# Counting the mask row in an early turn of the projections instead of a late one

## The edit

The row of the mask is loaded behind the fifth pair of x in the queue that SyncE issues, ahead of the last three pairs of x and of all context. The byte row is cleared first of all on VectorE, with a semaphore of its own, and the wait of the later transfers for `zero_ready` stays. VectorE counts in turn -1, between the statistics of the fourth pair (`stats(3)`) and the first sums of squares (`squares(0)`), and no longer at the end of turn 4. The instructions of the count are the same.

```diff
-            for n in range(2, XP):
+            for n in range(2, 5):
+                sp.dma_start(xs[:, 2 * n:2 * n + 2, :], xt[:, 2 * n:2 * n + 2, :]).then_inc(d_x[n], 16)
+            sp.wait_ge(s["row_zero"], 1)
+            for n in range(CFULL):
+                sp.dma_start(mu8[64:65, n * 2 * P:(n + 1) * 2 * P], mask[:, S2 - (n + 1) * 2 * P:S2 - n * 2 * P]).then_inc(s["mask_in"], 16)
+            sp.dma_start(mu8[64:65, CFULL * 2 * P:CFULL * 2 * P + CREST], mask[:, 0:CREST]).then_inc(s["mask_in"], 16)
+            for n in range(5, XP):
                 sp.dma_start(xs[:, 2 * n:2 * n + 2, :], xt[:, 2 * n:2 * n + 2, :]).then_inc(d_x[n], 16)
...
             sp.wait_ge(s["zero_ready"], 1)
-            for n in range(CFULL):
-                sp.dma_start(mu8[64:65, n * 2 * P:(n + 1) * 2 * P], mask[:, S2 - (n + 1) * 2 * P:S2 - n * 2 * P]).then_inc(s["mask_in"], 16)
-            sp.dma_start(mu8[64:65, CFULL * 2 * P:CFULL * 2 * P + CREST], mask[:, 0:CREST]).then_inc(s["mask_in"], 16)
             sp.dma_start(xs[0:CREST, T + 2 * CFULL, :], crow[0:CREST, :]).then_inc(d_c[CFULL], 16)
...
+            e.memset(mu8[64:65, :], 0).then_inc(s["row_zero"], 1)
             e.memset(xs[:, T + 2 * CFULL:NT, :], 0.0)
-            e.memset(mcol[:, :], 0)
-            e.memset(mu8[64:65, :], 0).then_inc(s["zero_ready"], 1)
+            e.memset(mcol[:, :], 0).then_inc(s["zero_ready"], 1)
...
                 if a:
                     stats(i + 4)
+                if isinstance(i, int) and i == -1:
+                    count_context()
                 if f:
                     finish(i - 1, f)
                 if e_:
...
                     gamma_product()
-                if isinstance(i, int) and i == XP - 4:
-                    count_context()
                 if isinstance(i, int) and i == XP - 2:
                     key_bias()
```

More of the change, by code:

```diff
@@ L222, in xattn_ffn @@
         probh = arena[:, 0:QUAD * 2 * CHUNK].bitcast(BF16).rearrange("p (k e c two) -> p k e c two", k=QUAD, e=2, two=2)[:, :, :, :, 1]
-        names = """ln_in w_norm w_rest w_values w_proj mask_in w_ffn pairs_in ident_ready consts zero_ready count_step
+        names = """ln_in w_norm w_rest w_values w_proj mask_in row_zero w_ffn pairs_in ident_ready consts zero_ready count_step
             count_ready scale_ready limit_ready max_ps max_step max_taken qst_ready kq_ready shift_col shift_ps
```

## The program it belongs to

```python
valid   = arange(1601) < lenS2               # lenS2 between 1201 and 1601
mask    = logical_not(valid)                 # (1, 1601): True where a context row takes part

lat = _layernorm(x)                          # then, inside the attention:
xn  = layernorm(ctx_1024, ln_x_g, ln_x_b)
ln  = layernorm(lat, ln_l_g, ln_l_b)
q   = ln @ W_q
k, v = concatenate([xn @ W_kv, ln @ W_kv])   # context keys and latent keys
qn  = rmsnorm(q, q_gamma) * SCALE
kn  = rmsnorm(k, k_gamma)
sim = where(full_mask, qn @ kn.T, -big)      # latent keys are always in
x   = x + softmax(sim) @ v @ W_out + b_out
x   = x + ffn(_layernorm(x))                 # two products with ternary weights, a conv of 3 taps, silu
```

## Where the time went without the edit

| | |
|---|---|
| time, median of 3 runs | 446.03 us (445.86 to 446.63) |
| the profiled execution: its own time, its span | 446.62 us, 444.8 us |
| busy, share of the span | PE 92%, DVE 86%, ACT 70%, POOL 19% |
| chain that ended last, share of the span | PE 46%, DVE 32%, ACT 13%, issue 6%, DMA 3% |
| page's DMA issues: `xs<-in_x`, 256 KB each | 6.7 us from issue to landing |
| page's DMA issues: `xs<-in_ctx`, 256 KB each | 7.4 us from issue to landing |

### Profiler output for the unedited kernel

How to read it: one execution, slowest core, us unless ns; L and a number is a source line. 1 busy time by engine, 2 the same in 40 slices (tenths; PEclk the granted TensorE clock), 3 DMA queues, 4 the chain that set the end, 5 groups by cost and what they waited for, 6 DMA issues and landing times.

```text
span 444.8 us, 14226 instructions
## 1 busy us (share of the span) xinstructions
PE 409.3 (92%) x5918; PEld 277.0 (62%) x5918; DVE 383.0 (86%) x615; ACT 310.9 (70%) x360; POOL 84.6 (19%) x119
## 2 busy tenths in 40 slices
PE   1999987699999999999999999999999986899976
PEld 1666655366667666676676666666666653576764
DVE  4489999998978879879889879889879899999995
ACT  2456766475797867667666766756756677999985
POOL 2175555670000120010111000102001010212110
PEclk9999999999999999999999999999999996999999
DMA  7700020611111111111211201201111000000102
GB/s 224 209 1 1 1 72 1 214 39 49 62 41 46 62 38 50 61 39 46 65 38 38 74 29 47 67 32 50 38 37 50 3 1 4 0 26 24 49 25 72
DMA packets 27587, 22.52 MB, mean 51 GB/s; under 512 B 7232, under 2 KB 27268, under 8 KB 27524
## 3 DMA queue, kind: packets, MB, share of 16 engines
q1 hardware_dynamic: 26112, 21.59, 15.1%
q10 hardware_dynamic: 1412, 0.01, 0.2%
HBM read 6.91 MB, written 2.10 MB: 20 GB/s over the span
## 4 chain that ended last, share of the span: by engine, by line
PE 46%; DVE 32%; ACT 13%; issue 6%; DMA 3%; ACTq 0%; SPq 0%; POOL 0%; DVEq 0%; POOLq 0%
DVE arena L715 17%; PE sc L1623 10%; PE heads L1640 5%; ACT arena L1262 4%; PE heads L1641 4%; PE heads L1642 4%; PE heads L1449 3%; PE sc L1729 3%; ACT qq L1340 2%; PE by L1528 2%; PE sc L1460 2%; DMA kst<-kk 2%; ACT qq L1348 2%; ACT kk L1329 1%; ACT kk L1318 1%
## 5 line engine op out<-in xcount | busy, mean ns | idle before, releaser
L1262 ACT ACTIVATE arena<-sc,kb 128x1024 f32<-128x1024 f32 x160 | 169.9, 1113 | 77.0 <-PE sc L1623 77.0
L715 DVE SCALAR_TENSOR_TENSOR arena<-arena 128x1024 bf16<-128x1024 f32 x160 | 192.4, 1233 | 31.7 <-ACT arena L1262 31.6
L1640 PEld LDWEIGHTS heads<-v,arena 128*128 128x128 bf16 x1280 | 117.0, 97 | 41.3 <-issue 26.7
L1640 PE MATMUL heads<-v,arena 128*128 128x65 f16 x1280 | 130.9, 194 | 5.0 <-DVE arena L715 3.1
L1641 PE MATMUL heads<-v,arena 128*128 128x64 f16 x1280 | 129.9, 195 | 0.0
L1642 PE MATMUL heads<-v,arena 128*128 128x65 f16 x1280 | 129.3, 192 | 0.0
L1623 PE MATMUL sc<-qs,kst 64*128 64x512 f16 x960 | 118.0, 378 | 3.7 <-DVE kk L657 1.6
L1641 PEld LDWEIGHTS heads<-v,arena 128*128 128x128 bf16 x1280 | 118.8, 97 | 0.1
L1642 PEld LDWEIGHTS heads<-v,arena 128*128 128x128 bf16 x1280 | 118.8, 99 | 0.0
L1623 PEld LDWEIGHTS sc<-qs,kst 64*128 64x128 f16 x960 | 40.0, 94 | 49.6 <-issue 5.0
L493 POOL TENSOR_TENSOR ss<-ss,halves 128x16 f32<-128x16 f32 (+1 forms) x10 | 27.4, 2739 | 24.5 <-DVE ss L635 24.5
(11 more groups left out here) (213 smaller groups left out, 604.6 us busy)
## 6 DMA issues: line engine op xcount, KB each, us to landing
kst<-kk SPq DMA_DIRECT2D x80, 128.0 KB, 2.0
xs<-in_x SPq DMA_DIRECT2D x8, 256.0 KB, 6.7
qs<-qq SPq DMA_DIRECT2D x16, 128.0 KB, 2.0
out<-cbuf SPq DMA_DIRECT2D x7, 256.0 KB, 2.1
xs<-in_ctx SPq DMA_DIRECT2D x6, 256.0 KB, 7.4
xs<-in_L_ffn_w SPq DMA_DIRECT2D x1, 1024.0 KB, 5.7
cbuf<-in_L_ffn_w SPq DMA_DIRECT2D x1, 1024.0 KB, 8.3
arena<-in_L_xattn_W_kv SPq DMA_DIRECT2D x2, 256.0 KB, 4.7
```

What stands on the lines that cost most here:

```text
L715: e.scalar_tensor_tensor(out=rest[:, j, :, :], in0=prob[:, j, :, :], scalar=SHRINK, in1=probh[:, j, :, :], op0=ALU.mult, op1=ALU.subtract) ...
L1262: a_.activation(prob[:, j, :, :], sc[(j + 1) % 2][:, :, :], ACT.Exp, bias=kb[:, bass.ds(i * QUAD + j, 1)]).then_inc(exp_done[j], 1)
L1640: t_.matmul(o, hi, row[:, 0:OW], start=first and sub == 0, stop=False, skip_group_check=True)
```

## Timing with the edit

About level: a run takes 0.46% less time than it did.

The changed kernel takes 444.38 us (median of 8 executions, 443.41 to 445.29) against 445.97 us (8 executions, 445.77 to 447.33) before the change: ratio 0.9954, 95% interval 0.9940 to 0.9969. It is faster by about 0.46%. In a later session the same pair gave 0.9941 (0.9920 to 0.9962): medians of 444.21 us (five executions) and 446.82 us (22), a gain of 2.6 us. The profiled execution took 445.12 us, with a span of 443.3 us.

What follows compares the result with a forecast made beforehand. TensorE was taken to bound the kernel to about 50 us, then VectorE into attention. Removing the count brings 2.86 us, TensorE hands a little back, leaving 2.6: 446.0 - 2.6 = 443.4 us, between 442.7 and 444.8.

Steps and rivals of the forecast that it cites:

- What bounds the kernel there: Up to about 50 us TensorE, then VectorE almost without a hole into attention; count on that chain, removal worth 2.86 us.
- What TensorE gives back: Turn behind the old count: products run to 61.97 us regardless, transposes only about 0.8 us earlier; 2.6 of 2.86 us left.
- The new place is free: Count at 17.2 us, before the first sums of squares: 2.85 us fit VectorE's 3.43 us wait for ScalarE, 0.5 us over.
- The mask in time: Mask's seven transfers move from 11.9 to about 6 us of the queue and land by about 15 us, before the count.
- The strongest way to a slower kernel: Mask lands near 22 us or later, early pipeline waits 2 to 4 us, gain eaten: 446.5 us; slower given 0.04.
- The size of the whole: Whole kernel: 446.0 - 2.6 = 443.4 us, between 442.7 and 444.8; faster given 0.87.

## Afterwards

### Why the prediction was right, and where its sum was off

**What bounds the kernel there: right for the kernel before.** The forecast held that from about 50 us to the start of attention VectorE's program order sets the end, and that the count of the mask row stood in that order. From TensorE's second pair of projections to the issue of the feed-forward weights, the old order takes 58.43 us and the new one 55.87 us. With only the load of the mask moved and the count left late, it is 58.42 us. So the main cause of the measured gain is that 2.85 us of VectorE's work left a place where the engine had no idle time and went to one where it waited 3.43 us for ScalarE; that is worth 2.56 us.

In the changed kernel the chain of waits passes from TensorE to VectorE only at 62 us, and not at 50. There TensorE and ScalarE decide when VectorE's next low part of the keys begins. That is why not all of the 2.86 us came, and it means that still less work for VectorE between 50 and 62 us should bring nothing more; no run tests that.

**What TensorE gives back: right.** The forecast took 2.86 us for the instructions removed and left 2.6 us, since TensorE's products of the next turn end when they end. Measured are 2.56 us: 2.66 us up to the low part of the keys of the second turn behind the old place, and 0.10 us less by the end of the projections, so what followed did not move with it quite unchanged. The transposes that had waited 0.63 us for VectorE now follow with no idle time at 61.22 us, and that low part of the keys starts at 62.92 us instead of 66.17 us; 0.59 us of this is an earlier start of the pipeline. Without that it would be 63.51 us, where 63.5 us was forecast.

**The new place is free: right, and with more room than was said.** The forecast saw 0.5 us over. In three profiles of kernels with the single count and the early load, the first sums of squares still waited 0.21, 0.30 and 0.88 us for ScalarE. With the count left out altogether the same stretch takes 55.88 us, as with it. With the mask's reduction done twice the sums of squares come 2.0 us later, TensorE waits 1.04 us, and the stretch grows by 1.28 us. So VectorE's own idle time is not the whole slack: about 1 us more lies between the sums of squares and the first product on TensorE that needs VectorE behind them. Measured from TensorE's second pair, one kernel had them 1.0 us later and lost 0.10 us, the other 2.2 us later and lost 1.28 us.

**The mask in time: right; what the early load is worth stays open.** The forecast had it landing by about 15 us; all that is shown is that the count at 17.01 us had no wait for it. The strongest way to a slower kernel, a mask landing near 22 us that stalls the early pipeline and takes the gain, did not come about even with the load left behind all pairs: there the count waited 2.05 us, until 19.19 us, the stretch was 0.10 us longer, and the kernel took 444.81 us against 446.82 us of the kernel before in the same session. But in that profile TensorE came to its second pair 1 us later than in the changed kernel's, which covered most of the delay. In an execution that starts early the same landing should cost about 1 us, an estimate from the two slacks above.

**The size of the whole: off by 1 us in the first session and not in the second.** The forecast was 443.4 us, 2.6 us less than before; the measured median is 444.38 us, 1.6 us less. In a later session the medians are 444.21 and 446.82 us, again 2.6 us apart. The intervals of the two gains are 1.4 to 2.7 us and 1.7 to 3.6 us, and both hold the forecast, the first one barely. So part of how close the number came, or how far it was off, is chance.

The term that was left out of the sum is the clock: the forecast let everything behind the projections move with them unchanged. In the profiled execution of the changed kernel TensorE's granted clock fell to 0.50 (1.2 GHz) from a little after 85 us to 89 us, behind 13 us in which it was busy 7.4 us. The stretch from the weights to GpSimd's first copy of a finished row block took 74.53 us. In a second profile of the same program the clock stayed at 1.00 there and the stretch took 73.08 us; in the kernel before it was 73.28 us. The drop costs about 1.4 us where it falls (1.0 to 1.5 us against all seven profiles without it). Executions with a mean clock under 0.990 were three of the eight in the first session, and without them the mean is 444.02 us instead of 444.42. So the early drop accounts for about 0.4 us of the missing 1 us, if it is what lowered their clock, and for the other 0.6 us no cause is shown.

A second drop, that begins between 367 and 371 us and ends by 378 us, is in every profile. The stretch that holds it, from the first copy to GpSimd's first scale of the feed-forward part, took 227.23 and 228.02 us in two executions of the same kernel. The profile without the early drop has a span of 441.2 us, 3.6 us below that of the kernel before: 2.55 us in the stretch of the moved count, 0.49 us of an earlier start, 0.40 us in the stretch with the second drop, and 0.20 us in the stretch between, for which no cause is shown.

The page "TensorE: Matmul & The Clock Gate" of the Trainium skill says, under "What's actually happening", that the array is at half rate by default, that activity releases it, and that the moment of the change varies from run to run as it doesn't follow the kernel's start. The two levels and the variation between executions agree with the traces: the same program shows 0.50 in the 89th microsecond in one execution and 1.00 in the other.

**What stays open.** Low mean clocks, under 0.990, came in 11 of 33 executions of the kernels whose count stands early (without the one with extra products), and in 1 of 48 of those whose count stands late (the kernel before and the one with only the load moved). That suggests that the shifted schedule meets the drop more often. High mean clocks, 0.995 and more, came more often too, in 12 of 33 against 9 of 48, so a shorter second drop may be more frequent as well. The mean over all is 0.9915 against 0.9927. A drop of 4 us lowers the mean clock by about 0.0045 and costs 1.4 us, so the difference is, by estimate, 0.4 us of the gain. Only one of those executions was profiled with a low clock, so where the others fell is not shown, and whether the schedule or the chance of a few executions makes the difference isn't either. What sets off the drop is open as well. Seventeen extra products in that stretch did not settle it: one profile of that kernel had no drop at 85 us, but 5 of its 12 executions still had a mean clock of 0.985 or 0.988. And in three profiles without the drop, among them the one with the count left out (2.47 of 5 us), TensorE was less busy just before 85 us than in the one with it (2.70 of 5 us).

### What to carry to other kernels

Look for small work of one engine that stands in a stretch where that engine has no idle time, and for an earlier wait of the same engine that is longer than the work. The gain is the work less what the next engine then bounds, here 2.56 of 2.86 us, and it can be checked between two marks inside the kernel to 0.1 us while whole executions scatter by 2 us and more. The slack of the new place is read at the first consumer that starves: here VectorE's idle time left 0.2 us, and the consumer behind it allowed about 1 us more. After such a move, follow the chain of waits again: here it had passed to TensorE for two turns, so the next microsecond has to come from there.

### What the runs showed of the hardware

The start of the pipeline differs between the profiles by 1.2 us: the second pair of projections began between 19.57 and 20.80 us in eight profiles of seven programs. The two profiles of the same program are only 0.10 us apart, so how much of this is the program is not shown. Most of it comes before TensorE reaches full pace. In the changed kernel its first group of eight products of values takes 3.78 us and the next 1.89 us, while the granted clock reads 1.00 in the 5 us windows of both. What is slow in between varies: the group between them, eight projections of 128x512, took 3.60 us here and 4.13 us in the kernel with only the load moved.

```profile
10.06 3.78 PE L1452 MATMUL heads<-arena 128*128 128x256 f32 x8 [1.18 <-ACT arena L1203]
...
14.21 3.60 PE L1463 MATMUL sc<-arena 128*128 128x512 f32 x8
17.64 1.89 PE L1452 MATMUL heads<-arena 128*128 128x256 f32 x8
```

```profile
10.00:15.00 5.00, 4.94 (x14) 3.69 (x15) 2.21 (x7) 1.13 (x4) 0.96 (x3) 1.00 1.09 346
15.00:20.00 5.00, 5.00 (x20) 3.24 (x19) 4.56 (x11) 2.56 (x5) 0.89 (x2) 1.00 0.84 194
```

So the granted-clock column did not tell of this early half pace; the mean of one matmul did. Of drops within the kernel the column does tell, and the work in them was slower: one cost about 1.4 us for some 4 us at 0.50.
